# Routed experts: the small last block of an expert computed together with its first block

## The diff under test

An expert whose last block, not being its only one, has at most 64 rows gets a "double" job: its first block of 128 rows and that small block are computed together while the weights are there once. Double jobs come first, in a loop of their own, then the other jobs. The small block's rows lie with their high and low parts side by side in one operand of 128 columns, so that a weight tile takes two matmuls: both parts by the high weights into 128 partitions, and the high part by the low weights into the first 64. The last 64 partitions are added to the first ones afterwards, by ScalarE (copy) and VectorE (add). In a double job, each chunk's products for the small rows are issued ahead of those for the 128 rows. The small gate, up, hidden and output take the PSUM banks that alternated before, so in a double job each has one bank. The raw buffers go from nine to six, the router's tables are longer, and the accumulator in DRAM has 64 more spare rows. The number of double jobs is found on the chip, from the counts of rows.

```diff
-JC = JOBS + 1
-FEWEST_JOBS = (2 * NODES + BLK - 1) // BLK
+SMALL = BLK // 2
+MAIN = JOBS + 2
+JC = MAIN + EXPERTS + 1
...
+                dve.tensor_scalar(any_[:], count[:], 0.0, None, ALU.is_gt)
+                dve.tensor_scalar(blocks[:], count[:], float(BLK), None, ALU.is_gt)
+                link(dve.tensor_scalar(more[:], count[:], float(BLK + SMALL), None, ALU.is_gt))
+                for m in range(2, TT):
+                    dve.scalar_tensor_tensor(blocks[:], count[:], float(BLK * m), blocks[:], ALU.is_gt, ALU.add)
+                    link(dve.scalar_tensor_tensor(more[:], count[:], float(BLK * m + SMALL), more[:], ALU.is_gt, ALU.add))
+                link(dve.tensor_tensor(kinds[:, 0, :], blocks[:], more[:], ALU.subtract))
+                link(dve.scalar_tensor_tensor(kinds[:, 1, :], kinds[:, 0, :], -2.0, blocks[:], ALU.mult, ALU.add))
+                link(dve.tensor_tensor(kinds[:, 1, :], kinds[:, 1, :], any_[:], ALU.add))
+                for e in range(EXPERTS):
+                    link(dve.tensor_tensor(before[:, :, e + 1:e + 2], before[:, :, e:e + 1], kinds[:, :, e:e + 1], ALU.add))
+                link(dve.tensor_scalar(doubles[:], before[:, 0, EXPERTS:EXPERTS + 1], 1.0, None, ALU.max))
+                dve.tensor_copy(k.double_jobs[:], doubles[:])
+                link(dve.tensor_scalar(before[:, 1, :], before[:, 1, :], doubles[:, 0:1], None, ALU.add))
+                link(dve.tensor_scalar(ends[:], doubles[:], 2.0, None, ALU.add))
+                link(dve.tensor_tensor(ends[:], ends[:], before[:, 1, EXPERTS:EXPERTS + 1], ALU.max))
+                dve.tensor_scalar(k.last_job[:], ends[:], -1.0, None, ALU.add)
...
-RAWS = 9
+RAWS = 6
...
+        GATE_S, UP_S, H_S, X_S, Y_S = k.banks[1], k.banks[3], k.banks[7], k.banks[3], k.pair[0]
+        LO = slice(SMALL, 2 * SMALL)
+        HI = slice(0, SMALL)
...
+            with pool.Fori(0, doubles) as j:
+                pool.wait_ge(s["x_mm"], 2 * j + 2)
+                gather(j + 1)
+                gather_small(j + 1)
+                scatter(j)
+                scatter_small(j)
+            scatter_small(doubles)
...
+            def double_job(j):
+                for i in range(NC):
+                    if i < GU and i % 4 == 2:
+                        gate(j, i // 4, gate_bank(0))
+                        small_gate_low(j, i // 4)
+                    if i < GU and i % 4 == 3:
+                        small_gate(j, i // 4)
+                    if i in (4, 8, 12):
+                        small_up_low(j, i // 4 - 1)
+                    if i in (6, 10, 14):
+                        hidden_high(j, (i - 6) // 4, h_bank(0))
+                        small_hidden_high(j, (i - 6) // 4)
+                    if i == 16:
+                        gathered_high(j + 1, 0)
+                        gathered_high(j + 1, 1)
+                        act.wait_ge(s["xs_mm"], j + 2)
+                        act.activation(xs[:, :, 0, :], small_blocks(X_S, KD), ACT.Copy).then_inc(s["xs_hi"], 1)
+                    if i == 17:
+                        act.wait_ge(s["small_now_made"], j + 2)
+                        act.wait_ge(s["ys_mm"], j + 1)
+                        act.activation(ys.rearrange("p (h n) -> p h n", h=2), Y_S[LO, :, 0:DC], ACT.Copy)\
+                            .then_inc(s["ys_low"], 1)
+                        job_out(j)
+                    weight_high(*next_chunk(j, i + HIGH_LEAD))
...
+            def small_gate_sum(j, c):
+                dve.wait_ge(s["gate_low"], HCH * j + (c + 1))
+                dve.tensor_tensor(gate_s, GATE_S[HI, :], gate_s, ALU.add).then_inc(s["gate_sum"], 1)
+
+            def small_hidden(j, c):
+                dve.wait_ge(s["up_low"], HCH * j + (c + 1))
+                dve.tensor_tensor(up_s, UP_S[HI, :], up_s, ALU.add).then_inc(s["up_sum"], 1)
+                dve.wait_ge(s["silu_s"], HCH * j + (c + 1))
+                dve.wait_ge(s["up_sum"], HCH * j + (c + 1))
+                dve.tensor_tensor(hf_s, up_s, act_s, ALU.mult).then_inc(s["hf_s"], 1)
+
+            def small_hidden_low(j, c):
+                dve.wait_ge(s["hts_hi"], HCH * j + (c + 1))
+                dve.tensor_tensor(hts[:, c * DT:(c + 1) * DT, 1, :], small_blocks(H_S, DT),
+                                  hts[:, c * DT:(c + 1) * DT, 0, :].bitcast(F32), ALU.subtract).then_inc(s["hts_lo"], 1)
+
+            def small_out(j):
+                both = ys.rearrange("p (h n) -> p h n", h=2)
+                dve.wait_ge(s["ys_low"], j + 1)
+                dve.tensor_tensor(both, Y_S[HI, :, 0:DC], both, ALU.add).then_inc(s["ys_sum"], 1)
+                dve.wait_ge(s["ys_sum"], j + 2)
+                dve.tensor_scalar(ys, ys, small_w[0:SMALL, 0:1], None, ALU.mult).then_inc(s["ys_out"], 1)
...
+            def both_products(out, rows, w, first, last):
+                if first:
+                    pe.matmul(out, rows.rearrange("p a n -> p (a n)"), w[0], start=True, stop=False)
+                mm = pe.matmul(out[HI, :], rows[:, 0, :], w[1], start=False, stop=False)
+                if not first:
+                    mm = pe.matmul(out, rows.rearrange("p a n -> p (a n)"), w[0], start=False, stop=last)
+                return mm
+
+            def widen_double(j, i):
+                wait_low(pe, j, i)
+                c, part = divmod(i, 4)
+                if part == 0:
+                    pe.wait_ge(s["silu"], HCH * j + (HCH + c))
+                    pe.wait_ge(s["gate_sum"], HCH * j + (HCH + c))
+                if part == 2:
+                    pe.wait_ge(s["hf"], HCH * j + (HCH + c))
+                    pe.wait_ge(s["hf_s"], HCH * j + (HCH + c))
+                out, w = GATE_S if part < 2 else UP_S, wide_views(i)
+                for q in range(KD // 2):
+                    rows = xs[:, 3 * (part % 2) + q, :, :]
+                    both_products(out, rows, [b[:, q, :] for b in w], part % 2 == 0 and q == 0,
+                                  part % 2 == 1 and q == KD // 2 - 1)
+                if i in (5, 9):
+                    wait_small_hidden(j, i)
+                widen_rows(i, gate_bank(0) if part < 2 else up_bank(0)).then_inc(s["used"], 1)
+
+            def narrow_double(j, i):
+                n = i - GU
+                wait_low(pe, j, i)
+                if n % 2 == 0:
+                    pe.wait_ge(s["ht_lo"], HCH * j + (n // 2 + 1))
+                    pe.wait_ge(s["hts_lo"], HCH * j + (n // 2 + 1))
+                if n == 0:
+                    pe.wait_ge(s["silu"], HCH * j + 2 * HCH)
+                    pe.wait_ge(s["gate_sum"], HCH * j + 2 * HCH)
+                w = narrow_views(i)
+                for half in range(2):
+                    cols = slice(half * DC, (half + 1) * DC)
+                    for q in range(2):
+                        rows = hts[:, 2 * n + q, :, :]
+                        mm = both_products(Y_S[:, half, 0:DC], rows, [b[:, q, cols] for b in w], n == 0 and q == 0,
+                                           i == NC - 1 and q == 1)
+                if i == NC - 1:
+                    mm.then_inc(s["ys_mm"], 1)
+                if i == 13:
+                    wait_small_hidden(j, i)
+                narrow_rows(i, 0)
+                narrow_rows(i, 1).then_inc(s["used"], 1)
+
+            def double_job(j):
+                pe.wait_ge(s["x_lo"], 2 * j + 2)
+                pe.wait_ge(s["xs_lo"], j + 1)
+                pe.wait_ge(s["ys_sum"], j + 1)
+                for i in range(NC):
+                    if i < GU:
+                        widen_double(j, i)
+                    else:
+                        narrow_double(j, i)
+                    if i in (4, 8, 12):
+                        if i > 4:
+                            pe.wait_ge(s["ht_lo"], HCH * j + (i - 4) // 4)
+                        turn_hidden(j, (i - 4) // 4, h_bank(0))
+                    if i in (5, 9, 13):
+                        turn_small_hidden()
+                    if i == 15:
+                        pe.wait_ge(s["ht_lo"], HCH * j + HCH)
+                        pe.wait_ge(s["hts_lo"], HCH * j + HCH)
+                        pe.wait_ge(s["small_gathered"], 16 * j + 16)
+                        pe.wait_ge(s["gathered"], 16 * j + 16)
+                        turn_gathered(0)
+                        turn_gathered(1)
+                        turn_small_rows()
+
             pe.sem_inc(s["x_mm"], 2)
-            last = last_of(pe)
-            with pe.Fori(0, last) as j:
+            pe.sem_inc(s["xs_mm"], 1)
+            last, doubles = last_of(pe), doubles_of(pe)
+            with pe.Fori(0, doubles) as j:
+                double_job(j)
+            with pe.Fori(doubles, last) as j:
                 job(j, False)
             job(last, True)
```

More of the change, by code:

```diff
@@ L2775, in down, with turn_small @@
                     mm.then_inc(s["used"] if t == TT - 1 else s["o_mm"], 1)
+                    if (c, t) == (1, 2):
+                        turn_small()
+            def turn_small():
+                pe.wait_ge(s["small_in"], 16)
```

(183 more changed lines are left out.)

146 lines of the change are left out of this document (96 added, 50 removed).

## The computation

```python
g_s = jax.nn.silu(jnp.einsum('td,edf->etf', xf, Wg_s))
u_s = jnp.einsum('td,edf->etf', xf, Wu_s)
shared_out = jnp.einsum('etf,efd->td', g_s * u_s, Wd_s)
logits = xf @ W_router + expert_bias
top_vals, top_idx = jax.lax.top_k(logits, K_ACTIVE)      # K_ACTIVE = 2
rw = jax.nn.softmax(top_vals, axis=-1)
combine = jnp.zeros((T, E), xf.dtype).at[jnp.arange(T)[:, None], top_idx].set(rw)
g_r = jax.nn.silu(jnp.einsum('td,edf->etf', xf, Wg_r))   # Wg_r: 8 x 768 x 1536
u_r = jnp.einsum('td,edf->etf', xf, Wu_r)
out_e = jnp.einsum('etf,efd->etd', g_r * u_r, Wd_r)
routed_out = jnp.einsum('etd,te->td', out_e, combine)
return (shared_out + routed_out).reshape(B, S, D)
```

## Where the time went without the edit

| | |
|---|---|
| median of 3 runs | 2122.28 us (2116.27 to 2122.84) |
| the profiled execution's own time | 2113.18 us |
| its span in the profile | 2111.4 us |
| mean granted TensorE clock | 0.973 |
| TensorE busy with matmuls | 1976.1 us, 94% of the span |
| VectorE busy | 1309.3 us, 62% |
| ScalarE busy | 958.3 us, 45% |
| DMA | 308.11 MB, mean 146 GB/s |

### One profiled run, no edit

The page is one execution under the profiler, slowest core; times in us unless marked ns, Lnnn a source line. Parts: engine busy times, 40 slices in busy tenths (PEclk is TensorE's granted clock), DMA queues, the critical chain, the costliest instruction groups (busy, mean ns, idle before and its releaser), DMA issues. The chain is left out here.

```text
span 2111.4 us, 33655 instructions
## 1 busy us (share of the span) xinstructions
PE 1976.1 (94%) x13442; PEld 1871.0 (89%) x13442; DVE 1309.3 (62%) x1896; ACT 958.3 (45%) x1197; POOL 84.5 (4%) x69
## 2 busy tenths in 40 slices
PE   5899889999999999997999789897999999999999
PEld 4899779999999999997899788896888888888899
DVE  8556666444334345446466657556888988989832
ACT  6345512222121122124466533314777777777720
POOL 0000000000000000000001000001010010010000
PEclk9999889999999999998999989899999999999999
DMA  3311235121211131102200050427999999999831
GB/s 86 104 33 31 60 96 114 53 71 36 71 51 56 31 90 53 40 30 68 60 16 31 1 180 23 141 83 284 385 386 371 380 372 368 379 376 368 311 111 37
DMA packets 184233, 308.11 MB, mean 146 GB/s; under 512 B 13022, under 2 KB 87262, under 8 KB 183734
## 3 DMA queue, kind: packets, MB, share of 16 engines
q1 hardware_dynamic: 179110, 290.15, 39.3%
q0 software_dynamic: 4736, 16.23, 3.3%
q10 hardware_dynamic: 272, 0.07, 0.0%
HBM read 286.01 MB, written 20.40 MB: 145 GB/s over the span
## 5 line engine op out<-in xcount | busy, mean ns | idle before, releaser
L183 PE MATMUL psum<-products_room 128*128 128x512 f32 (+1 forms) x2880 | 605.0, 368 | 2.2 <-issue 2.2
L183 PEld LDWEIGHTS psum<-products_room 128*128 128x128 f32 x2880 | 521.4, 189 | 62.7 <-issue 2.5
L183 PE MATMUL psum<-ring_hi,xt_sb 128*128 128x256 f32 (+3 forms) x1920 | 359.3, 285 | 11.5 <-DVE m_v L636 3.7
L3214 DVE TENSOR_TENSOR products_room<-moe_raw,products_room 128x1536 fp32r<-128x1536 f32 x167 | 292.8, 1755 | 46.0 <-ACT products_room L3161 45.2
L183 PEld LDWEIGHTS psum<-ring_hi,xt_sb 128*128 128x128 f32 (+1 forms) x1920 | 303.8, 191 | 12.8 <-issue 5.3
L3161 ACT ACTIVATE products_room<-moe_raw 128x1536 fp32r<-128x1536 f32 x167 | 248.4, 1489 | 92.7 <-PE psum L183 80.1
L183 PE MATMUL psum<-ring_lo,xt_sb 128*128 128x256 f32 (+3 forms) x960 | 272.8, 284 | 0.0
L183 PEld LDWEIGHTS psum<-ring_lo,xt_sb 128*128 128x128 f32 (+1 forms) x960 | 182.9, 190 | 0.0
L3214 DVE TENSOR_TENSOR products_room<-re_more,products_room 128x1536 fp32r<-128x1536 f32 x84 | 147.2, 1755 | 20.5 <-ACT products_room L3161 20.4
L139 DVE TENSOR_TENSOR ring_lo<-ring_raw,ring_hi 128x1536 fp32r<-128x1536 f32 (+1 forms) x65 | 121.5, 1870 | 56.5 <-ACT ring_hi L128 56.4
L183 PE MATMUL psum<-ring_hi,gnn_sb 128*128 128x256 f32 (+1 forms) x810 | 149.1, 285 | 7.8 <-PEq L1365 4.2
(11 more groups left out here) (443 smaller groups left out, 2730.7 us busy)
## 6 DMA issues: line engine op xcount, KB each, us to landing
moe_raw<-in_L_ffn_Wg_r SPq DMA_DIRECT2D x70, 768.0 KB, 9.8
moe_raw<-in_L_ffn_Wu_r SPq DMA_DIRECT2D x56, 768.0 KB, 7.3
moe_raw<-in_L_ffn_Wd_r SPq DMA_DIRECT2D x42, 768.0 KB
re_more<-in_L_ffn_Wd_r SPq DMA_DIRECT2D x42, 768.0 KB, 9.5
re_more<-in_L_ffn_Wu_r SPq DMA_DIRECT2D x28, 768.0 KB, 8.2
ring_raw<-in_L_gnn_w_rel SPq DMA_DIRECT2D x18, 896.0 KB, 5.1
re_more<-in_L_ffn_Wg_r SPq DMA_DIRECT2D x14, 768.0 KB
ring_raw<-in_L_mix_W_qkv SPq DMA_DIRECT2D x24, 384.0 KB, 4.3
```

What stands on the lines that cost most here:

```text
L183: mm = pe.matmul(out, lhs[a], rhs[b], start=(first and i == 0), stop=(last and i == 2))
L3214: dve.tensor_tensor(wlo[:, i % RING, :], raw[i % RAWS], whi[:, i % RING, :].bitcast(F32), ALU.subtract)\
```

## On the chip

New time over old: 0.9738, so faster.

The changed kernel took 2064.45 us (median of 4 runs, 2061.82 to 2071.61) against 2122.56 us before: a ratio of 0.9738 over all runs (the two medians alone give 0.9726), 95% interval 0.9707 to 0.9769. Run again beside the experiments it took 2067.34 us against 2116.03, ratio 0.977, interval 0.9741 to 0.9798. By the medians the gain is 49 to 58 us.

What follows compares the result with a forecast made beforehand. The prediction took TensorE to bound the routed stage: 13.2 us gross saved for each pair, 12 us net after bank and output waits, times 4.5 pairs is 54 us off 2122 us, giving 2068 us, range 2045 to 2093.

Steps and rivals of the forecast that it cites:

- TensorE bounds the stage: Routed stage: 1512 products of 512 columns on TensorE, 108 for each of 14 blocks, set its time; 40.0 us a block.
- the second load and the splits: Routed stage, each pair: the second load of 14.2 MB of weights and its splits go, but weren't on the path.
- The forecast of the price for such a riding block: Double job: riding rows cost 26.8 us of products and transposes, plus 1 to 1.5 us for banks and waits.
- The loss of the second bank for gate, up and hidden: Double job: banks no longer alternate; with the wait for the small output to be read, 1 to 1.5 us.
- The number of pairs: Routed stage: 4 or 5 pairs of blocks, not in the trace; three pairs give 2086 us, six 2050.
- the sum: Routed stage: 13.2 us gross, 12 us net for each pair, times 4.5 is 54 us, giving 2068 us.
- the longer tables on VectorE: Router's tables: the longer table making on VectorE hides behind the shared experts' products.
- The rival that would have ended slower: Single blocks: one pair only, six raw buffers leave 12 blocks waiting 2 us each for weights, 2134 us; slower 0.06.

## Review

### Why the prediction was right

The forecast was 2068 us in a range of 2045 to 2093; 2064.45 us were measured, 2067.34 in the second series.

The main cause is TensorE's matmuls. The rows of a small block that ride in a double job have their high and low parts side by side in one stationary operand, so a weight tile takes two matmuls and not three, and four pairs of blocks went from 80.0 to 68.0 us each in the trace: 48 us. With a third matmul for every weight tile put back, and weights still loaded and split once for both blocks, the kernel took 2109.69 us, 0.9971 of before, and a double job 80.2 us, what two blocks had taken. So loading and splitting a weight once in place of twice is worth nothing by itself in a steady job here; the 12 us come with the joint operand. The prediction had put it so: TensorE bounds the stage, the second load and the splits were not on its path.

That does not make the shared load useless. A small block in a job of its own with the joint operand would ask TensorE for about 28 us, but VectorE for 31.6 us of splits (18 times 1.755) and the DMA queues for 14.2 MB, 37 to 38 us at the 369 to 384 GB/s that stretches of 40 us in this stage showed, with no idle time of the DMA engines in the jobs beside it (share 1.04 before). By this estimate the joint operand alone would have saved 2 to 3 us for each pair, and sharing the weights is what lets the shorter row of matmuls count. No run tried it.

The forecast of the price for such a riding block, 26.8 us of products and transposes and 1 to 1.5 us of waits, was met: 68.0 less 40.0 is 28.0 us, with 1.1 us of wait in it, TensorE standing until the small output's banks are read. The loss of the second bank for gate, up and hidden costs nothing in a steady job. Issuing the riding rows' gate and up products behind the others instead of ahead of them changed nothing either (2067.40 against 2067.34 us).

The number of pairs was a guess from 1250 rows, eight experts and 14 blocks: "4 or 5", with 4.5 in the sum. It was four; 48 us in place of 54. With only two of them allowed the kernel took 2089.61 us, so the gain goes by the pair, 11.1 us by these medians. That the forecast came so near is in part luck: 6 us too many for the pairs stood against some 4 us at the start of the stage that the sum did not have.

What the sum left out is the start of the stage. From the end of the shared expert's products to the first transpose of the next block's gathered rows, the first block of the kernel before took 15.9 us longer than the same stretch of a later block, with TensorE idle for 2.2, 3.9 and 5.7 us and a granted clock of 0.87 over 40 us, against 1.00, the 2.4 GHz level, later. The changed kernel's first job is a double one and lost 11.7 us, with waits of 3.6, 0.4, 0.4 and 2.4 us and a clock of 0.94 over 76 us. That is 4 us more of gain, and other profiles have it too: 10.4 us were lost when the changed kernel ran again and when it had two pairs only, 11.8 with the riding rows' products behind the others.

The kernel with the third matmul put back has the same buffers and the same order of first loads, but its first job uses the weights more slowly still; it lost 7.8 us there and took 2109.69 us against 2116.03 for the kernel before in the same series, though its steady jobs gained nothing. That points to the slower use of the weights in a double job. What the order of the first loads adds was not tried.

On the cost side the router's phase has 0.6 us of transposes more; no wait of TensorE ends on the longer tables on VectorE. 48.0 + 4.2 - 0.6 is 51.6 us, and from the router's first product to the end the trace has 52.0 us less.

The rival that would have ended slower needed six raw buffers in place of nine to starve the single blocks. They take 40.0 us as before, with TensorE busy for 39.67 us of them, at 369 GB/s.

With a stationary operand of 64 columns a matmul of 512 columns starts 0.23 us behind the one before it, as with 128, although its weight load is 136 and not 191 ns. That is why a block of 64 rows at three matmuls a tile saved nothing over one of 128, and why filling the free half of the operand did. The Trainium skill has, on its page "TensorE: Matmul & The Clock Gate" (section "Step-by-step: what each phase is for", on filling the array), that a matmul's throughput goes by its moving columns alone; the trace agrees.

### What to carry to other kernels

Where TensorE is the bound, count matmuls times moving columns, not rows: a half-filled stationary operand cost what a full one did, 0.23 us for 512 columns. In a split-precision product the high and low parts of 64 rows fill one operand together and turn three products into two, at the price of a copy and an addition across halves. Sharing a weight load gained nothing by itself where TensorE was the bound, even with the DMA engines busy throughout at 369 GB/s and VectorE busy for 90% of a job. But look at what binds next before matmuls are taken away: by the estimate above the loads would have held a job of 28 us, had they not been shared.

### What the runs showed of the hardware

In single jobs the DMA engines showed no idle time (share 1.03, 369 GB/s) and TensorE was busy 39.67 of 40.00 us; with DMA down to 191 GB/s about as many matmuls as two such jobs have (397 and 400 records) took 80.2 us. The heavier traffic cost TensorE nothing that shows. How much faster DMA could go is not shown: in the kernel before it moved 384 GB/s from 1517 to 1557 us, also in jobs of 40.0 us.

A stationary operand of 64 columns was loaded in 136 ns against 191 for 128, but the matmuls of 512 columns followed each other at 0.23 us with either.
